# The order of the column blocks in an attention's matmuls: 512, 128 in full precision, 256, 384

## The edit

The attention takes its blocks in the order 0, 3, 2, 1, that is 512 columns, 128 in full precision, 256, 384. The accumulation starts on the first as before and is closed, with `att_ready`, by the last 384-column matmul.

```diff
 S_ORDER = (0, 1, 3, 2)
+A_ORDER = (0, 3, 2, 1)
...
-                    for j in range(TB - 1):
+                    for j in A_ORDER:
                         cols = slice(P_AT[j], P_AT[j] + P_LEN[j])
-                        three(att[:, j * P:], v_hi[r, b][:, j, e], v_lo[r, b][:, j, e], p_hi[:, cols], p_lo[:, cols], j == 0, False)
-                    pe.matmul(att[:, K_COLS:], v_last[r, b][:, e], p_last[:], start=False, stop=True,
-                              skip_group_check=True).then_inc(att_ready, 1)
+                        if j == TB - 1:
+                            pe.matmul(att[:, K_COLS:], v_last[r, b][:, e], p_last[:], start=False, stop=False, skip_group_check=True)
+                        else:
+                            mm = three(att[:, j * P:], v_hi[r, b][:, j, e], v_lo[r, b][:, j, e], p_hi[:, cols], p_lo[:, cols],
+                                       j == A_ORDER[0], j == A_ORDER[-1])
+                    mm.then_inc(att_ready, 1)
```

## The computation

```python
qkv = silu(xn @ qkv_w.T)                        # q, k, v of 128 columns for each head
scores = einsum('bhnd,bhmd->bhnm', q, k) * decay(n - m)      # zero for m > n
attn = einsum('bhnm,bhmd->bhnd', scores, v)
attn = attn * rsqrt(mean(attn * attn, -1) + EPS) * norm_w    # mean over all heads
out = sigmoid(xn @ gate_w.T) * attn @ out_w.T
```

## Where the time went without the edit

| what | value |
|---|---|
| median of 3 runs | 1096.39 us (1094.84 to 1096.84) |
| profiled execution | 1096.27 us, its span 1094.4 us |
| granted TensorE clock, mean | 0.997 of full speed |
| PE busy | 1075.3 us, 98% of the span |
| PE weight loads | 945.3 us, 86% |
| VectorE, ScalarE, GpSimd busy | 65%, 63%, 58% |

### Profiler output for the unedited kernel

The page is one execution under the profiler, slowest core; times in us unless marked ns, Lnnn a source line. Parts: engine busy times, 40 slices in busy tenths (PEclk is TensorE's granted clock), DMA queues, the critical chain, the costliest instruction groups (busy, mean ns, idle before and its releaser), DMA issues.

```text
span 1094.4 us, 18992 instructions
## 1 busy us (share of the span) xinstructions
PE 1075.3 (98%) x5902; PEld 945.3 (86%) x5902; DVE 713.3 (65%) x1207; ACT 687.5 (63%) x1400; POOL 638.6 (58%) x626
## 2 busy tenths in 40 slices
PE   5999999999999999999999999999999999999998
PEld 5888889888898888988888888988889888998897
DVE  6777575666647576675756667475766757566666
ACT  8577565666667665675756766576666756567631
POOL 5837554484637647376544846367473765548653
PEclk9999999999999999999999999999999999999999
DMA  7203120110201202021111102012020211112222
GB/s 280 83 5 106 37 66 21 45 63 26 63 19 45 75 24 67 0 86 38 48 38 43 62 24 62 19 43 62 24 81 0 81 43 48 39 44 63 63 78 77
DMA packets 41605, 60.04 MB, mean 55 GB/s; under 512 B 3936, under 2 KB 21600, under 8 KB 41568
## 3 DMA queue, kind: packets, MB, share of 16 engines
q1 hardware_dynamic: 40992, 59.01, 17.1%
q10 hardware_dynamic: 576, 0.56, 0.1%
HBM read 52.74 MB, written 6.82 MB: 54 GB/s over the span
## 4 chain that ended last, share of the span: by engine, by line
PE 93%; ACT 2%; DVE 2%; POOL 2%; issue 1%; DMA 0%; ACTq 0%; SPq 0%; DVEq 0%; POOLq 0%
PE bank_q L1793 8%; PE bank_q L1795 8%; PE bank_q L1794 8%; PE bank_p L1793 5%; PE bank_p L1795 5%; PE bank_p L1794 5%; PE bank_r L1793 5%; PE bank_r L1795 5%; PE bank_r L1794 5%; PE outp L1793 5%; PE outp L1794 5%; PE outp L1795 5%; PE att L1793 3%; PE score L1795 3%; PE score L1793 3%; PE att L1795 3%
## 5 line engine op out<-in xcount | busy, mean ns | idle before, releaser
L408 POOL TENSOR_TENSOR w_lo<-combo,w_hi 128x768 fp32r<-128x768 f32 (+1 forms) x128 | 166.8, 1310 | 141.1 <-ACT w_hi L605 140.9
L408 POOL TENSOR_TENSOR w_lo<-raw,w_hi 128x256 fp32r<-128x256 f32 (+1 forms) x128 | 131.7, 1032 | 126.8 <-ACT w_hi L605 126.4
L457 POOL TENSOR_TENSOR sum_sq<-sum_sq,square 128x512 f32<-128x512 f32 x64 | 82.9, 1295 | 79.5 <-ACT square L754 79.5
L1361 DVE TENSOR_TENSOR acc<-acc,outp 128x512 f32<-128x512 f32 x116 | 79.5, 685 | 59.3 <-PE outp L1795 58.3
L1793 PE MATMUL bank_q<-c_hi,w_hi 128*128 128x512 f32 x276 | 109.9, 398 | 0.0
L1795 PE MATMUL bank_q<-c_hi,w_lo 128*128 128x512 f32 x276 | 108.0, 391 | 0.0
L1794 PE MATMUL bank_q<-c_lo,w_hi 128*128 128x512 f32 x276 | 107.7, 390 | 0.0
L1273 DVE TENSOR_TENSOR score<-score,table 128x512 f32<-128x512 f32 (+1 forms) x128 | 75.9, 628 | 42.1 <-PE score L1795 42.1
L605 ACT ACTIVATE p_hi<-score 128x896 fp32r<-128x896 f32 (+1 forms) x128 | 81.2, 649 | 34.8 <-DVE score L1273 33.4
L1793 PE MATMUL outp<-wo_hi,g_hi 128*128 128x512 f32 x252 | 99.6, 395 | 3.2 <-DVE acc L1398 2.8
L1221 DVE TENSOR_TENSOR xs<-bank_r,xs 128x512 f32<-128x512 f32 x64 | 44.2, 691 | 88.9 <-ACT xs L605 61.1
(11 more groups left out here) (277 smaller groups left out, 3481.5 us busy)
## 6 DMA issues: line engine op xcount, KB each, us to landing
raw<-w_chunks SPq DMA_DIRECT2D x165, 256.0 KB, 2.9
near_dram<-near SPq DMA_DIRECT2D x2, 2048.0 KB, 10.1
table<-near_dram SPq DMA_DIRECT2D x32, 128.0 KB, 2.0
y<-x SPq DMA_DIRECT2D x8, 256.0 KB, 3.6
out<-acc SPq DMA_DIRECT2D x7, 256.0 KB, 2.0
acc<-x SPq DMA_DIRECT2D x6, 256.0 KB, 7.6
acc<-x ACTq DMA_DIRECT2D x2, 256.0 KB, 3.9
hw_dram<-acc SPq DMA_DIRECT2D x1, 512.0 KB, 2.8
```

What stands on the lines that cost most here:

```text
L408: pool.tensor_tensor(piece(w_lo[i % 2], j), piece_source(i, j), piece(w_hi[i % 2], j).bitcast(F32), ALU.subtract).then_inc(wlo[j], 1)
L457: pool.tensor_tensor(sum_sq[:, s % 2, :], sum_sq[:, s % 2, :], square[:], ALU.add).then_inc(summed, 1)
L1361: dve.tensor_tensor(tile, tile, outp, ALU.add).then_inc(acc_done, 1)
```

## A guess before measuring

The prediction took TensorE to bound the kernel, the chain being 93% PE. The pair's equal cost in both places summed to zero and att_ready moved 0.01 us, so no change: 1096.3 us, between 1094.8 and 1097.8.

## On the chip

The edit hardly moved the run time (-0.19%).

The changed kernel takes 1094.07 us (median of 13 runs, 1092.27 to 1095.12); beside it the kernel before took 1096.23 us (13 runs, 1093.63 to 1097.44). The ratio is 0.9981 with a 95% interval of 0.9973 to 0.999: faster by 2.16 us, or 0.19%.

A forecast was written before the change was run, and what follows sets the result against it.

The forecast's parts named there:

- sum of zero on TensorE: Over the ten matmuls of each attention: no matmul added or removed, the pair's cost equal in both places, so no net change.
- TensorE bounds the kernel: Whole kernel: the chain of waits is 93% PE, without a gap in the two windows read; the other engines lie behind.
- The pair costs 0.14 + 0.09 = 0.23 us in either place: Attention: 0.14 us to the next matmul's start plus about 0.09 us in its follower, whether last or inside the group.
- The scores already hold the new pattern: Scores: pair at 565.10, a 256-column matmul 0.14 us later, taking 0.37 us against 0.28 for its successor, again 0.09.
- The attention that was read: Window around one attention, with the pair at 585.84 and the product at 585.98; its prices were counted 64 times.
- The pair costs 0.04 us more inside the group: Attention, behind 512 and ahead of 256 columns: weight load not hidden, 64 x 0.04 = 2.6 us, 1099.0 us; slower: 0.08.
- att_ready goes up at the same moment: End of the attention: 0.25 us behind the product's start before, 0.26 after on the old scale; 0.01 us, nothing.

## Afterwards

### Why the prediction was wrong

The forecast was no change, 1096.3 us within 1094.8 to 1097.8; the kernel took 1094.07 us, 0.19% less than before (interval of the ratio 0.9973 to 0.999). The forecast gave "within 0.2%" a chance of 0.84, and the change is of that size; but the time is below the stated range, and the forecast's sum of zero on TensorE is not what the traces show.

In this section an ordinary attention is the fourth of a pass of the loop, and its followers are the 512-column matmuls behind it. Its time runs from its first matmul to the second matmul of the product behind it (the group), and on over the next eleven distances. "The 512s", "the 384s" and "the 256s" are the three matmuls of a block with that many columns, and the pair is the full-precision matmul of the last block.

**The main cause of the measured gain** is that the full-precision pair no longer stands directly behind the 256-column matmuls. With the pair alone moved behind the 512s, and the rest in the old order, one ordinary attention with its eleven following distances took 4513 ns instead of 4567: 54 ns less, of which 48 came back in the 512-column matmuls that follow the group. They went 226 to 227 ns apart, where before they had gone at up to 237 for ten matmuls. That kernel took 1092.6 us against 1095.51. The other half of the change, the 256s ahead of the 384s, takes half of this away: it adds 27 ns with the pair in its new place (4540 against 4513) and 26 with no pair at all (4320 against 4294), by making the group 11 ns shorter and the followers 37 to 38 ns longer. Only where the pair stays last does the swap gain (4533 against 4567), since there it is the swap that takes the pair out from behind the 256s; with the swap made, moving the pair on to behind the 512s adds 7 ns (4540 against 4533). The net is 27 ns for an ordinary attention and 0.22 us for a pass, 8 x 0.22 = 1.76 us, which lies inside the interval of the measured 2.16 us.

Point by point:

- *TensorE bounds the kernel, and the change is priced by the distances between its matmuls.* Right: the chain is 93% PE before and after.
- *The pair costs 0.14 + 0.09 = 0.23 us in either place.* This is the step that failed. By two kernels that leave the last block of keys out, and with it the pair (one run of each; the distances of like attentions in a trace agree to 1 or 2 ns), it costs 4567 - 4294 = 273 ns when it stands last behind the 256s, and 4540 - 4320 = 220 ns in the place that the change gives it. In three other places it costs 213 to 219 ns: behind the 512s with the old order of the rest (4513 - 4294), behind the 384s ahead of the 256s (4507 - 4294), and last behind the 384s (4533 - 4320). The price had been read from the pair's nearest neighbours. These show 220 to 225 ns in both places (137 or 138 to the next start, and 83 to 87 more on the distance behind its follower). The missing 47 to 48 ns were spread over the next ten matmuls, at 10 ns and less each. A reading that stops at the first follower can't see them.
- *The swap of the 256s and the 384s.* The sum had no term for it. Where the pair keeps its place or is left out, it costs 26 to 27 ns an attention, so that the change gains 53 - 26 = 27 ns and not 53.
- *The scores already hold the new pattern.* They hold the pair ahead of the 256s, but not what surrounds it. The scores go 512, 384, pair, 256; the change goes 512, pair, 256, 384. And the scores that were read stand between 256-column products, so that no 512 follows them in which a slower pace could be seen. Their 0.14 and 0.09 us were the same, but their tail was not. The attention in the scores' own order took the shortest pass of the five complete kernels, 127.71 us, and 1091.41 us in all, with the followers of an ordinary attention at 227 ns from the start.
- *The attention that was read.* It was the first of a pass, behind products of 256 columns, with TensorE already at the slower pace as it began (its 512s went 233, 236 and 229 ns apart). For that one attention the forecast holds: 4562 ns before and 4561 after, though by luck. With no pair the two orders take 4301 and 4341 ns there, so the pair costs 261 ns in its old place and 220 in its new one, and the swap takes the 40 back. The other seven of a pass gain 26 or 27 ns, one of them 59. One instance out of eight, and the odd one, stood for all.
- *The pair costs 0.04 us more inside the group*, the rival on the other side. It didn't come: 220 ns inside against 273 at the end.
- *att_ready goes up at the same moment, so nothing behind it changes.* Near enough: the last matmul of an ordinary attention ends 1957 ns behind the first one's start before, and 1940 after; in the first of a pass it is 1958 and 1961.

At the end of the kernel some of the gain is given back, by the one profiled execution of each. The wait for `p_lo` ahead of the last attention is 0.4 us before and 1.0 after; the waits of PE show it, before and then after:

```profile
PE att L1793 <- DVE p_lo L1288: 0.4, 1, 0.4
```

```profile
PE att L1794 <- DVE p_lo L1289: 1.0, 1, 1.0
```

And the stretch behind the last wait for an addition is 0.73 us longer. This second item is TensorE's clock. In both kernels TensorE waits 2.8 us for the last additions, and then has 18 matmuls left. The view of busy times by stretch shows, before, the stretch in which it starts again and the one of its last matmuls (stretch, its length, the busy times of PE, its weight loads, DVE, ACT and POOL, the granted clock, the DMA share and GB/s):

```profile
1087.00:1088.00 1.00, 0.77 (x3) 0.72 (x4) 0.74 (x2) 0.00 (x0) 0.00 (x0) 0.88 1.02 395
...
1091.00:1092.00 1.00, 0.81 (x6) 0.60 (x5) 0.64 (x2) 0.00 (x0) 0.00 (x0) 0.92 0.62 242
```

and after:

```profile
1085.00:1086.00 1.00, 0.79 (x2) 0.73 (x3) 0.72 (x2) 0.00 (x0) 0.00 (x0) 0.50 1.02 395
...
1090.00:1091.00 1.00, 0.67 (x4) 0.37 (x2) 0.30 (x1) 0.00 (x0) 0.00 (x0) 0.50 0.60 226
```

The clock fell to 0.50 of full speed, the 1.2 GHz level, in both. In the execution after it was there as the matmuls started again (1085.21). In the one before they started at 1087.23, and the clock was 0.88 over that microsecond and 0.50 over the next. Before it is back at 0.92 in the last stretch, where after it isn't. Whether this differs from run to run isn't known from one trace of each, and it is no part of the cause: it works against the gain.

What stays open is why the followers slow down. In an ordinary attention, whose own 512s go at full pace, the rows say this: three 256s with 512s directly behind them leave nothing, with or without the pair ahead of the 256s; 256s with 384s behind them, or with the pair behind them, leave followers of 223 to 237 ns, which take nine or ten matmuls to return to 227, through nearly the same numbers each time. With 384s and then the pair behind the 256s it takes only five. In the first attention of a pass, which starts at the slower pace, this does not hold: both complete orders that end on the 256s leave slow followers there too (2531 and 2532 ns for the eleven), and only 512, 384, 256 without the pair leaves 2494. The Trainium skill, in "TensorE: Matmul & The Clock Gate", section "Back-to-back issue gap", says that in a stream of weight loads and matmuls the spacing is set by both, pipelined through a reorder window. The rows agree that a 256-column matmul's spacing isn't its columns alone: it ranged from 113 to 128 ns by its neighbours. Whether that window has a part in the slow followers, no run here shows.

### What to carry to other kernels

Where TensorE runs without a gap, price a move of one matmul over the dozen matmuls behind it and not over its neighbours, best as the distance between two fixed points of one pass: 0.03 us for an attention was invisible in any two rows, and it came to some 0.2% of the kernel over 64 of them. Read an instance that stands in the same surroundings as most. When a group of mixed widths runs between full-width matmuls, try the order in which its shortest matmuls are followed directly by full-width ones; with the pair in the same place that alone parted 2493 ns from 2531 in the followers here. Behind a stream of 256-column products it gained nothing (4574 ns against 4561).

### What the runs showed of the hardware

- A 512-column fp32r matmul with its own weight load has two paces, though the granted clock is 1.00 throughout the stretch: 226.7 ns, and a slower one of 223 to 237 ns, which fades within five to ten matmuls behind the groups above. It came after 256s followed by 384s or by the full-precision pair, and after a long stream of 256-column matmuls (233, 236 and 229 ns).
- The three 256-column matmuls of an attention went 113, 119 and 120 ns apart between 512s and 384s, 128, 117 and 125 between 384s and 512s, and 127, 118 and 126 between 384s and the pair.
- The full-precision pair of 128 columns cost 213 to 220 ns in four places of an ordinary attention, and 273 ns last behind the 256s.
- Without a change of clock or a wait, the order of the same ten matmuls moved an attention and its followers between 4507 and 4567 ns, and the kernel between 1091.41 and about 1096 us.
